# A graph-layer kernel whose one-hot rows are made two node groups ahead, in four sets, with the products of a piece between a group's first and further steps

## The chip, the cores and the metric

One Trainium2 chip, one of its cores. The time is the device time of one execution in microseconds (us); the runs shown are three executions of the kernel before, and their median is the figure that the change is compared with. TensorE does the matrix products, VectorE, ScalarE and GpSimd the element-wise work, SyncE (its queue is SPq in the profile) starts the transfers. In the profile they are PE, DVE, ACT, POOL and SP.

## The reference, cut to what matters

`x` is 3125 nodes by 256 features. 50,000 edges (`src`, `dst`, `edge_weight`), sorted by `dst`, crowd at the low node numbers, since `dst` is 3125 times the square of a uniform number.

```python
# layer 0: weighted neighbour sum, linear, residual, normalized
msgs = edge_val[:, None] * X[edge_col]
h = segment_sum(msgs, edge_row, num_segments=N) @ W.T + b
x = layernorm(x + h)
# layer 1: five rounds of mean aggregation over the same graph
agg = segment_sum(x[src], dst) / maximum(deg, 1)
out = relu((0.1 * x0 + 0.9 * agg) @ W)      # five times
x = layernorm(x + out)
```

The kernel does both layers with dense adjacency matrices: one of counts (for layer 1) and one of summed weights (for layer 0), 25 blocks of 128 nodes each way.

## The kernel before

The stretch that the change is about builds these matrices. The columns are made for 16 `dst` nodes at a time, a **group** (WIN = 16): 196 groups, 8 to a **block** of 128 nodes. The edges lie in chunks of 128. A **step** takes two chunks (q = 0, 1) and adds them to the group's counts and weights in PSUM. Each group has a **first step**, and as many **further steps** as its chunks need, none to several, in a loop whose bounds are read from a table (`bounds`).

One step on its engines (`one_step` in each engine's function):
- GpSimd writes the scalars of a chunk (`scal`, L481), once per q.
- VectorE makes, per q, the one-hot of the source's low part (`lo_rows[.., 0, :]`, L800) and of the key (`key_rows`, L802), and for q = 0 the low half of the weight rows (L806): five operations.
- ScalarE makes the high half of the weight rows for both q (L578) and the low half for q = 1 (L581): three operations.
- TensorE multiplies: counts (L1046), high weights (L1049), low weights (L1052), per q: six products of 400 columns.

When all steps of a group are in PSUM, ScalarE copies the weights (L591) and the counts (L594) out, and VectorE stores what the f16 copy of the weights lost (`weights_lo`, L788). PSUM holds two groups (`side`). Layer 0 runs a block behind: the weight columns of a finished block are transposed by DMA (L368), in 8 **pieces** of 3 or 4 blocks each, into four slots; TensorE multiplies a piece with `y` (`multiply_piece`, L1072, 9 or 12 products), and VectorE adds the result to `h` (`add_piece`, L815). `PAIRS` gives the additions of a piece: 2, 1, 2, 1, 2, 1, 2, 2, the last of them of half width, so 12 whole and one half per block.

`block_windows` orders this on each engine by hand, group by group (k in a block). Before, the rows have three sets, used by name: `_even` and `_odd` for the first steps of groups in turn, and `_further` for every further step. In turn k
- VectorE: first and further steps of group k+1, `weights_lo` of group k, the additions of piece k-3;
- ScalarE: the two copies of group k, then the rows of group k+1, first and further;
- TensorE: products of group k+1, first and further, then piece k-2;
- GpSimd: scalars of group k+1.

TensorE starts group k+1 only when group k-1 has left PSUM (`cnt_copied`, `wgt_copied`). VectorE overwrites a row set only when TensorE has used it (`rows_used`). From node block 4 on, four blocks are the body of a hardware loop that runs five times (`Fori(1, NB // TURN)`).

Two adjacency blocks live in the place of later data and are moved out and back by DMA (`adj_scratch`, L362 and L376). After this stretch come the rest of layer 0, the first normalization, and layer 1, which fills the second half of the time and is not touched.

## Time and profile before

| what | value |
|---|---|
| three runs | 1528.14, 1528.63, 1530.93 us; median 1528.63 |
| the profiled execution | 1530.2 us, of which the span of the records is 1528.4 |
| instructions in the span | 32804 |
| granted clock of TensorE, mean | 0.992 of full speed |
| group stretch (first to last L788) | 104.63 to 722.40 us |
| busy over the whole span | PE 92%, DVE 62%, ACT 40%, POOL 12% |

A profile records one execution. Times are from the start of the span. Two things must be known to read it here. An operation's record runs to the end of its last write, while the next one may start before that; so work per operation is the distance from start to start. And a wait is counted from the end of the record before, so it is short by that overlap.

### The profile page before, as it was taken

The numbers are of one execution on the slowest core, as the hardware profiler recorded it, in microseconds if no ns is written. First come the engines' busy times: TensorE is split into PE (matmuls) and PEld (weight loads), VectorE is DVE, ScalarE is ACT, GpSimd is POOL, SyncE is SP. The second block draws the span as 40 slices with busy tenths as digits, with TensorE's granted clock in tenths as the row PEclk, the third lists the DMA queues.
The fourth block names the chain that finished last, engine by engine and source line by source line (L and its number), as shares of the span: only waits on it lengthen the run. The fifth ranks groups of instructions, "written<-read, shape, count | busy, mean of one in ns | idle before, by whom it ended". The sixth has DMA issues, their size and how long they took to land.

```text
span 1528.4 us, 32804 instructions
## 1 busy us (share of the span) xinstructions
PE 1411.8 (92%) x8448; PEld 794.4 (52%) x8449; DVE 953.3 (62%) x2902; ACT 612.4 (40%) x1700; POOL 189.5 (12%) x729
## 2 busy tenths in 40 slices
PE   3777899999999999899889999999999999999996
PEld 2422455555555555555555555555555555555553
DVE  6566799999999989999876773222122221223434
ACT  1567777777767767676651111111111111110000
POOL 2422222222222211111220000000000000000000
PEclk9999999999999999999999999999999999999999
DMA  3000243333333333444340001110111101131013
GB/s 110 1 0 1 59 89 60 62 60 64 68 72 75 71 76 78 77 84 85 101 150 25 25 25 37 37 37 19 37 36 37 37 19 37 37 122 36 20 37 102
DMA packets 188833, 84.29 MB, mean 55 GB/s; under 512 B 161519, under 2 KB 187363, under 8 KB 188294
## 3 DMA queue, kind: packets, MB, share of 16 engines
q1 hardware_dynamic: 188678, 82.61, 22.6%
q8 instruction: 51, 0.84, 0.2%
q14 instruction: 104, 0.85, 0.2%
HBM read 31.85 MB, written 11.40 MB: 28 GB/s over the span
## 4 chain that ended last, share of the span: by engine, by line
PE 70%; DVE 11%; issue 8%; ACT 6%; DVEq 1%; ACTq 1%; POOLq 1%; POOL 0%; DMA 0%; SPq 0%
PE ps L1148 41%; PE ps L1049 6%; PE ps L1129 5%; PE ps L1072 5%; PE ps L1046 5%; PE ps L1052 5%; DVE h L815 4%; ACT lo_rows L578 2%; ACT wadj L591 2%; DVE lo_rows L800 2%; DVE key_rows L802 1%; DVE lo_rows L806 1%; PE ps L524 1%; ACT adj L594 1%; ACT xs L628 1%
## 5 line engine op out<-in xcount | busy, mean ns | idle before, releaser
L1148 PE MATMUL ps<-adj,xs 128*128 128x448 f16 x3500 | 673.4, 353 | 4.0 <-POOL xs L505 2.3
L1148 PEld LDWEIGHTS ps<-adj,xs 128*128 128x128 f16 x3500 | 343.1, 98 | 319.3 <-issue 5.9
L1072 PE MATMUL ps<-y,wadjT 128*128 (+2 forms) x1875 | 238.7, 273 | 11.6 <-DVE h L815 4.7
L1046 PE MATMUL ps<-key_rows,lo_rows 128*128 128x400 f16 x658 | 221.2, 336 | 26.6 <-DVE key_rows L802 20.7
L578 ACT ACTIVATE lo_rows<-lo_rows,scal 128x128 f16<-128x128 f16 x658 | 231.1, 398 | 29.6 <-DVE lo_rows L800 29.3
L1049 PE MATMUL ps<-key_rows,lo_rows 128*128 128x400 f16 x658 | 222.0, 337 | 21.2 <-ACT lo_rows L578 10.3
L957 DVE TENSOR_TENSOR mean<-ps,inv 128x448 f32<-128x448 f32 x70 | 43.6, 623 | 302.0 <-PE ps L1148 298.3
L675 ACT ACTIVATE hT<-x0T 128x448 f16<-128x448 f32 x70 | 40.4, 577 | 468.3 <-DVE x0T L959 468.3
L1052 PE MATMUL ps<-key_rows,lo_rows 128*128 128x400 f16 x658 | 220.3, 335 | 0.9
L1072 PEld LDWEIGHTS ps<-y,wadjT 128*128 128x128 f16 (+1 forms) x1875 | 173.4, 98 | 77.9 <-issue 26.9
L481 POOL TENSOR_TENSOR scal<-tab,win_key 128x4 f32 (+1 forms) x658 | 146.3, 225 | 508.9 <-ACT lo_rows L578 296.0
L802 DVE TENSOR_SCALAR key_rows<-iota_key,scal 128x400 f16<-128x400 f16 x658 | 209.2, 318 | 0.0
L815 DVE TENSOR_TENSOR h<-ps,h 128x512 f32<-128x512 f32 (+1 forms) x325 | 204.5, 660 | 6.4 <-PE ps L1072 6.4
L800 DVE TENSOR_SCALAR lo_rows<-iota_lo,scal 128x128 f16<-128x128 f16 x658 | 163.8, 249 | 54.4 <-PE ps L1052 26.8
L591 ACT ACTIVATE wadj<-ps 128x400 f16<-128x400 f32 x196 | 98.8, 504 | 157.5 <-PE ps L1052 147.1
L581 ACT ACTIVATE lo_rows<-lo_rows,scal 128x128 f16<-128x128 f16 x329 | 129.4, 393 | 0.0
L1046 PEld LDWEIGHTS ps<-key_rows,lo_rows 128*128 128x128 f16 x658 | 64.3, 98 | 106.1 <-issue 46.6
L788 DVE TENSOR_TENSOR wadj<-ps,wadj 128x400 f16<-128x400 f32 x196 | 111.5, 569 | 9.8 <-ACT wadj L591 7.7
L1049 PEld LDWEIGHTS ps<-key_rows,lo_rows 128*128 128x128 f16 x658 | 64.2, 98 | 98.7 <-ACT lo_rows L578 68.7
L970 DVE SCALAR_TENSOR_TENSOR xs<-ps,xs 128x256 f16<-128x256 f32 x100 | 42.5, 425 | 111.5 <-ACT xs L679 111.5
L594 ACT ACTIVATE adj<-ps 128x400 f32 (+1 forms) x196 | 97.5, 498 | 0.0
L1052 PEld LDWEIGHTS ps<-key_rows,lo_rows 128*128 128x128 f16 x658 | 64.3, 98 | 52.0 <-DVE lo_rows L806 10.8
(126 smaller groups left out, 754.3 us busy)
## 6 DMA issues: line engine op xcount, KB each, us to landing
x0T<-x0T_scratch SPq DMA_DIRECT2D x35, 448.0 KB, 3.9
inv<-inv_scratch SPq DMA_DIRECT2D x28, 224.0 KB, 3.9
x_scratch<-h SPq DMA_DIRECT2D x5, 640.0 KB, 3.0
x0T_scratch<-x0T_ring SPq DMA_DIRECT2D x25, 128.0 KB, 2.2
h<-x_scratch SPq DMA_DIRECT2D x1, 3200.0 KB, 10.9
h<-in_x SPq DMA_DIRECT2D x1, 3072.0 KB
wadjT<-wadj SPq DMA_TRANSPOSE x192, 2.7
adj_scratch<-adj SPq DMA_DIRECT2D x1, 1600.0 KB, 5.8
```

What stands on the lines that cost most here:

```text
L481: nc.gpsimd.tensor_tensor(out=scal[:, s, q, :], in0=tab[:, chunk + q, :], in1=win_key[:, w, :], op=ALU.subtract).then_inc(scal_ready[s][q], 1)
L578: nc.scalar.activation(rows[:, q, 1, :], rows[:, q, 0, :], ACT.Copy, scale=scal[:, s, q, 2:3]).then_inc(wh_made[s][q], 1)
L581: nc.scalar.activation(rows[:, q, 2, :], rows[:, q, 0, :], ACT.Copy, scale=scal[:, s, q, 3:4]).then_inc(wl_made[s][q], 1)
L591: nc.scalar.activation(wadj[slot][:, :, 0, bass.ds(column, WIN)], ps[:, WGT + side, 0:NB * WIN].rearrange("p (b j) -> p b j", j=WIN), ACT. ...
L800: nc.vector.tensor_scalar(rows[:, q, 0, :], iota_lo[:], scal[:, s, q, 1:2], None, ALU.is_equal).then_inc(lo_made[s][q], 1)
L802: nc.vector.tensor_scalar(key_rows[s][:, q], iota_key[:], scal[:, s, q, 0:1], None, ALU.is_equal).then_inc(key_made[s][q], 1)
L815: nc.vector.tensor_tensor(out=h[:, 2 * q:2 * q + n, :], in0=ps[:, L0B + q % 4, 0:n * D].rearrange("p (b c) -> p b c", c=D), in1=h[:, 2 * q ...
L1046: nc.tensor.matmul(ps[:, CNT + side, 0:NB * WIN], lo_rows[s][:, q, 0, :], keys, start=first, stop=True, skip_group_check=True)
L1049: nc.tensor.matmul(ps[:, WGT + side, 0:NB * WIN], lo_rows[s][:, q, 1, :], keys, start=first, stop=True, skip_group_check=True)
L1052: nc.tensor.matmul(ps[:, WGT + side, 0:NB * WIN], lo_rows[s][:, q, 2, :], keys, start=False, stop=True, skip_group_check=True).then_inc(ro ...
L1072: last = nc.tensor.matmul(to, wadjT[p % SLOTS][0:rows, b - PIECES[p][0], a, :], y[0:rows, d * 2 + c, :], start=(n == 0), stop=(n == 2))
L1148: last = nc.tensor.matmul(ps[:, AGG + n % 2 * 2 + k, 0:GW], xs[:, layer % 2, b, c, k * P:(k + 1) * P], adj[:, g * GH:(g + 1) * GH, b, :], ...
```

## The change

Each engine's turn k is now written in another order, and the first steps have four sets of rows (`SETS = 4`), set k mod 4, so that they can be made two groups ahead. The set of further steps stays a single one.
- VectorE: first step of group k+2, the additions of the piece, further steps of group k+1, `weights_lo` of group k.
- ScalarE: first rows of group k+2, the two copies of group k, further rows of group k+1.
- TensorE: first step of group k+1, piece k-2, further steps of group k+1.
- GpSimd: first scalars of group k+2, further scalars of group k+1.

The two more sets of rows take room at the start of `adj`, so three adjacency blocks instead of two are moved out, 2400 KB instead of 1600, after node block 2 instead of after node block 1; they are brought back after the last copy.

```diff
-    FURTHER = 2
+    SETS, FURTHER = 4, 4
-    AWAY = 19
+    AWAY, NAWAY = 18, 3
...
-    def all_steps(eng, pair, side, window, one_step):
-        one_step(side, eng.snap(pair + 1), eng.snap(pair + 2), None)
+    def row_set(d, k):
+        return k % SETS, d * (WPB // SETS) + k // SETS
+    def first_step(eng, d, k, one_step):
+        s, use = row_set(d, k)
+        one_step(s, eng.snap(use + 1), eng.snap(use + 2), None)
+    def further_steps(eng, window, one_step):
         with eng.If(window[0] < window[1]):
             with eng.Fori(window[0], window[1]) as step:
                 one_step(FURTHER, eng.snap(step + 1), eng.snap(step + 2), step)
...
-                if d == 1:
-                    sp.wait_ge(cnt_copied, count(cnt_copied, 2 * WPB))
-                    sp.dma_start(adj_dram, adj[:, 2 * AWAY:2 * AWAY + 4].rearrange("p h b c -> p (h b c)")).then_inc(adj_spilled, 16)
+                if d == NAWAY - 1:
+                    sp.wait_ge(cnt_copied, count(cnt_copied, NAWAY * WPB))
+                    sp.dma_start(adj_dram, adj[:, 2 * AWAY:2 * (AWAY + NAWAY)].rearrange("p h b c -> p (h b c)")).then_inc(adj_spilled, 16)
...
             # ScalarE
             def block_windows(d, place_, slot, n):
                 for k, window in enumerate(block_bounds(act, regs, d, n)):
-                    pair, side = d * (WPB // 2) + k // 2, k % 2
-                    copy_window(place_, slot, k, pair, side, window[0])
-                    weight_rows(pair + side, 1 - side, window)
+                    if still(d, k + 2):
+                        first_step(act, d, k + 2, weight_rows)
+                    copy_window(place_, slot, d, k, window[0])
+                    if still(d, k + 1):
+                        further_steps(act, window, weight_rows)
...
             # VectorE
             def block_windows(d, slot, n, before):
                 for k, window in enumerate(block_bounds(dve, regs, d, n)):
-                    pair, side = d * (WPB // 2) + k // 2, k % 2
-                    onehot_steps(pair + side, 1 - side, window)
-                    weights_lo(d * WPB + k, slot, k * WIN, side)
+                    if still(d, k + 2):
+                        first_step(dve, d, k + 2, onehot_rows)
                     if k >= 3 and before >= 1:
                         add_piece(d - 1, k - 3)
                     elif k < 3 and before >= 2:
                         add_piece(d - 2, k + 5)
+                    if still(d, k + 1):
+                        further_steps(dve, window, onehot_rows)
+                    weights_lo(d * WPB + k, slot, k * WIN, k % 2)
...
             # TensorE
             def block_windows(d, n, before):
                 for k, window in enumerate(block_bounds(pe, regs, d, n)):
-                    w = d * WPB + k
-                    window_products(w + 1, d * (WPB // 2) + k // 2 + k % 2, 1 - k % 2, window)
+                    if still(d, k + 1):
+                        first_products(d, k + 1)
                     if k >= 2 and before >= 1:
                         multiply_piece(d - 1, k - 2)
                     elif k < 2 and before >= 2:
                         multiply_piece(d - 2, k + 6)
+                    if still(d, k + 1):
+                        further_steps(pe, window, products((k + 1) % 2))
```

What the order of instructions becomes is shown at two places, both inside the hardware loop. The numbers in the names tell the sets apart: before, `lo_rows_91` is the further set and `lo_rows_55`, `lo_rows_89` are the two first sets; after, `lo_rows_95` is the further set, and `lo_rows_55`, `_89`, `_91` and `_93` are the four first sets.

VectorE before, from a further step to the additions and the next group:

```order
L800 TENSOR_SCALAR lo_rows_91<-iota_lo,scal 128x128
L802 TENSOR_SCALAR key_rows_92<-iota_key,scal 128x400
L800 TENSOR_SCALAR lo_rows_91<-iota_lo,scal 128x128
L802 TENSOR_SCALAR key_rows_92<-iota_key,scal 128x400
L806 TENSOR_SCALAR lo_rows_91<-lo_rows_91,scal 128x128
L318 REGISTER_ALU
L318 COMPARE_AND_BRANCH
L317 UNCONDITIONAL_BRANCH
L788 TENSOR_TENSOR wadj_54<-ps,wadj_54 128x25x16
L815 TENSOR_TENSOR h<-ps,h 128x512 x2
L286 TENSOR_LOAD bounds
```

VectorE after, from `weights_lo` of one group through the next turn's first step and additions to the entry of its further loop:

```order
L816 TENSOR_TENSOR wadj_54<-ps,wadj_54 128x25x16
L826 TENSOR_SCALAR lo_rows_89<-iota_lo,scal 128x128
L828 TENSOR_SCALAR key_rows_90<-iota_key,scal 128x400
L826 TENSOR_SCALAR lo_rows_89<-iota_lo,scal 128x128
L828 TENSOR_SCALAR key_rows_90<-iota_key,scal 128x400
L832 TENSOR_SCALAR lo_rows_89<-lo_rows_89,scal 128x128
L839 TENSOR_TENSOR h<-ps,h 128x512 x2
L334 REGISTER_ALU x2
L334 COMPARE_AND_BRANCH
L335 UNCONDITIONAL_BRANCH
L335 ISA
L825 REGISTER_ALU
```

The additions moved from behind `weights_lo` to between first and further step, and `weights_lo` to the end of the turn.

ScalarE before, one group, whose copies stand ahead of both kinds of rows:

```order
L591 ACTIVATE wadj_54<-ps 128x25x16
L594 ACTIVATE adj<-ps 128x25x16
L578 ACTIVATE lo_rows_55<-lo_rows_55,scal 128x128 x2
L581 ACTIVATE lo_rows_55<-lo_rows_55,scal 128x128
L317 REGISTER_ALU x2
L317 COMPARE_AND_BRANCH
L318 UNCONDITIONAL_BRANCH
L318 ISA
L578 ACTIVATE lo_rows_91<-lo_rows_91,scal 128x128 x2
L581 ACTIVATE lo_rows_91<-lo_rows_91,scal 128x128
```

ScalarE after, one group:

```order
L602 ACTIVATE lo_rows_93<-lo_rows_93,scal 128x128 x2
L605 ACTIVATE lo_rows_93<-lo_rows_93,scal 128x128
L612 REGISTER_ALU
L614 ACTIVATE wadj_54<-ps 128x25x16
L617 ACTIVATE adj<-ps 128x25x16
L334 REGISTER_ALU x2
L334 COMPARE_AND_BRANCH
L335 UNCONDITIONAL_BRANCH
L335 ISA
L602 ACTIVATE lo_rows_95<-lo_rows_95,scal 128x128 x2
L605 ACTIVATE lo_rows_95<-lo_rows_95,scal 128x128
```

The rows of a first step, now those of a later group, moved ahead of the copies; the further rows stayed behind them.

## Rows read from the trace of the kernel before

**Rows 1.** The page's first line.
```profile
span 1528.4 us, 32804 instructions
```

**Rows 2.** Engines by stretch: stretch, its length, busy us (xinstructions), granted clock.
```profile
104.63:194.31 89.68, 73.43 (x370) 31.66 (x369) 64.76 (x286) 64.36 (x189) 22.56 (x105) 1.00 0.15 38
194.31:333.44 139.13, 132.78 (x847) 76.33 (x847) 135.07 (x507) 103.92 (x316) 38.12 (x160) 1.00 0.33 63
333.44:722.40 388.96, 363.18 (x2359) 209.86 (x2357) 369.56 (x1241) 277.69 (x808) 76.77 (x349) 1.00 0.39 75
```

**Rows 3.** L800 alone in the same stretches; two of them are a step.
```profile
104.63:194.31 89.68, 26.09 (x104) 1.00 0.15 38
194.31:333.44 139.13, 39.91 (x160) 1.00 0.33 63
333.44:722.40 388.96, 86.69 (x350) 1.00 0.39 75
```

**Rows 4.** Timeline of VectorE: start, length, operation.
```profile
510.77 0.25 DVE L800 TENSOR_SCALAR lo_rows<-iota_lo,scal 128x128 f16<-128x128 f16 x1
...
511.73 0.57 DVE L788 TENSOR_TENSOR wadj<-ps,wadj 128x400 f16<-128x400 f32 x1
512.21 1.28 DVE L815 TENSOR_TENSOR h<-ps,h 128x512 f32<-128x512 f32 x2
513.40 0.25 DVE L800 TENSOR_SCALAR lo_rows<-iota_lo,scal 128x128 f16<-128x128 f16 x1
```

**Rows 5.** Waits of VectorE, stretch by stretch (us, times, longest).
```profile
DVE lo_rows L800 <- PE ps L1052: 19.0, 13, 1.8
DVE lo_rows L800 <- POOL scal L481: 5.7, 10, 0.7
...
DVE lo_rows L800 <- PE ps L1052: 3.9, 11, 0.6
...
DVE lo_rows L800 <- issue: 9.3, 4, 2.6
DVE wadj L788 <- ACT wadj L591: 7.7, 19, 1.4
```

**Rows 6.** Timeline of all engines, a group with two further steps.
```profile
157.19 0.50 ACT L591 ACTIVATE wadj<-ps 128x400 f16<-128x400 f32 x1 [0.61 <-PE ps L1052]
...
157.60 0.25 DVE L800 TENSOR_SCALAR lo_rows<-iota_lo,scal 128x128 f16<-128x128 f16 x1
...
157.98 0.69 ACT L578 ACTIVATE lo_rows<-lo_rows,scal 128x128 f16<-128x128 f16 x2
...
158.44 0.34 PE L1049 MATMUL ps<-key_rows,lo_rows 128*128 128x400 f16 x1 [0.83 <-ACT lo_rows L578]
...
158.62 0.33 PE L1052 MATMUL ps<-key_rows,lo_rows 128*128 128x400 f16 x1
...
159.90 0.33 PE L1052 MATMUL ps<-key_rows,lo_rows 128*128 128x400 f16 x1
...
160.36 0.26 DVE L800 TENSOR_SCALAR lo_rows<-iota_lo,scal 128x128 f16<-128x128 f16 x1 [1.72 <-PE ps L1052]
...
160.66 0.82 ACT L578 ACTIVATE lo_rows<-lo_rows,scal 128x128 f16<-128x128 f16 x2 [0.82 <-DVE lo_rows L800]
...
161.38 0.39 ACT L581 ACTIVATE lo_rows<-lo_rows,scal 128x128 f16<-128x128 f16 x1
```

**Rows 7.** The same view, a group without further step.
```profile
516.35 0.51 ACT L591 ACTIVATE wadj<-ps 128x400 f16<-128x400 f32 x1 [0.62 <-PE ps L1052]
...
516.88 0.57 DVE L788 TENSOR_TENSOR wadj<-ps,wadj 128x400 f16<-128x400 f32 x1 [0.26 <-ACT wadj L591]
```

**Rows 8.** Transfers: size, median us from issue to landing.
```profile
wadjT<-wadj SPq DMA_TRANSPOSE x192, 2.7
adj_scratch<-adj SPq DMA_DIRECT2D x1, 1600.0 KB, 5.8
```

**Rows 9.** GpSimd's line alone, 130 to 720 us: ns min/median/max.
```profile
L481 POOL TENSOR_TENSOR scal<-tab,win_key x584: 193/199/526, 130.3 to 718.9; 128x4 f32 x192, 128x4 f32<-128x4 bf16 x3
```

More of the change, by code:

```diff
@@ L436, in link @@
                 pool.wait_ge(pool_chain, chain[0])
-            start(pool, *scal_ready[0], *scal_ready[1], *scal_ready[2])
+            start(pool, *(s for side in scal_ready for s in side))
             nc.gpsimd.memset(dst_raw[:], FAR).then_inc(raw_cleared, 1)
@@ new lines, in first_scalars, with further_scalars @@
+            def first_scalars(d, k, chunk):
+                first_step(pool, d, k, lambda s, before, this, step: scalars(s, d * WPB + k, chunk, before))
+            def further_scalars(d, k, window):
+                further, _, chunk0, _ = window
+                shift = pool.snap(chunk0 + Q - further * Q)
+                further_steps(pool, window, lambda s, before, this, step: scalars(s, d * WPB + k, step * Q + shift, before))
+            window = load_first(pool, regs)
+            first_scalars(0, 0, window[2])
@@ L992, in _ @@
         def _(pe):
-            start(pe, turned, product, l0_done, *rows_used[0], *rows_used[1], *rows_used[2])
+            start(pe, turned, product, l0_done, *(s for side in rows_used for s in side))
             pe.wait_ge(consts_made, 8)
```

155 lines of the change are left out of this document (84 added, 71 removed).

## Prediction

> **What bounds the kernel now.** I read four views in this order: the engines by stretch, the start-to-start distances in VectorE's timeline, VectorE's waits, and then the timeline of all engines around a wait. The change touches only the stretch in which the groups are made, 104.63 to 722.40 us, which is 617.8 of the 1528.4 us [rows 1, 2]. I cut it in three at starts of `weights_lo`: **A**, 16 groups with many further steps and few additions; **B**, 40 groups with just one further step each; **C**, 139 groups, most with none.
>
> How much of it is VectorE's own work? The rows give the price from start to start: a step of five operations 0.96 us, `weights_lo` 0.48, two additions 1.19, so 0.60 each [rows 4]. I use 0.955, 0.485 and 0.60, and 0.33 for the half-width addition, so 7.53 us of additions in a full block. Half the count of L800 is the number of steps: 52, 80 and 175 [rows 3].
> - A: 52 x 0.955 + 16 x 0.485 + 8 x 0.60 = 62.2 us of 89.7. Lost 27.5.
> - B: 80 x 0.955 + 40 x 0.485 + 5 blocks x 7.53 = 133.4 of 139.1. Lost 5.7.
> - C: 175 x 0.955 + 139 x 0.485 + 17.4 blocks x 7.53 = 365.5 of 389.0. Lost 23.5.
>
> So VectorE is the bound, and not an operation of it leaves with this change. All that can be won is in the 56.7 us that it loses, and the question is what each wait waits for. In A it is TensorE's use of the further set (19.0 us in 13 waits) and GpSimd's scalars (5.7); in B TensorE again (3.9); in C four long stops with no releaser (9.3 us, 2.6 the longest), one each time the hardware loop starts over, and ScalarE's copy of the weights (7.7 us, 19 times) [rows 5]. The waits are a little less than the losses, because each is counted from the end of a record that overlaps the next.
>
> **A: from the first to the second further step.** Before, ScalarE's order is copies, first rows, further rows. VectorE starts the first further step at 157.60 and the second at 160.36, 2.76 us later, because ScalarE copies first (157.19), comes to the first rows at 157.98, and the further rows and TensorE follow from there [rows 6]. After, count from the start of VectorE's first step. ScalarE's first operation starts 0.30 us later, its third at 1.02 (160.36, 160.66, 161.38), the next could start 0.29 on (two of L578 are 0.69 long, one 0.40), at 1.31. The copies take 0.79 (157.19 to 157.98), so the further rows start at 2.10. From there TensorE needs 0.46 to L1049 and 0.18 to L1052 (157.98, 158.44, 158.62), and VectorE starts 0.46 after L1052 (159.90, 160.36): 3.20 [rows 6]. The first further step began at 0.955, so the distance is 2.25 us instead of 2.76, or less where it was less: I take 0.45 saved. That is 11 groups without additions, and one more ahead of the stretch: 5.4 us. The three groups with additions in front of the further step have the copies hidden by them; I take 0.2 each. **A gives 6.0**; bounds: 1 us if TensorE is as late as now, 8 if each group gains the whole 0.5 and GpSimd's waits shrink. The rest of A's loss stays: in the further loop each step waits for the one before, since that set is still single.
>
> **B: the further set is free in time.** VectorE waits 3.9 us for TensorE there. Between two uses of the further set VectorE does the same as before: `weights_lo`, one or two additions and a first step. What changes is when TensorE has used the set. After, VectorE's further step starts 1.56 or 2.16 us into its turn; ScalarE takes it up at 2.10 or 2.46, after its copies, and by the 1.10 us above (0.46 + 0.18 + 0.46) the set is free at 3.20 or 3.56. The next further step comes a whole turn later (2.99 or 3.59 by own work), at 4.55 at the earliest. **B gives 5.7**, the whole loss; bounds 0 and 5.7. What hides the products is that TensorE gets first steps that were ready a turn ago; if it can't keep up, it is rival 1.
>
> **C: one wait goes, another comes.** The four stops of the hardware loop stay: 9.3 + 4 x 0.09 = 9.7. The other 13.8 us are waits for ScalarE's copy, because the copy waited for the further or first products just made. After, these products are a turn old. But the copy of group k now stands behind the first rows of group k+2, which VectorE makes in the same turn. The earliest copy starts at 1.31 after VectorE's first step starts, and L788 starts 0.53 after the copy (516.35, 516.88) [rows 6, 7]: 1.84. With its own 0.485 a turn can't be shorter than 2.33 us. A turn without a further step has 0.955 + 0.485 + 0.60 = 2.04 with one addition and 2.64 with two. Only those with one addition lose, 0.29 each. 175 steps in 139 groups leave 36 further ones, so 103 groups without; 3 of 8 pieces have one addition: 39 groups, 11.3 us. **C gives 13.8 - 11.3 = 2.5**; bounds: 13.8 if ScalarE is quicker than that, and a loss if it is slower (rival 2).
>
> **What else moves.** The register and branch instructions are fewer, and lie behind 0.5 us and longer operations on VectorE. The move of three blocks out is 1.5 x 5.8 = 8.7 us instead of 5.8, and now the transposes of node block 2 stand behind it on SyncE's queue: landing at 8.7 + 2.7 = 11.4 us [rows 8]. TensorE wants the first piece after two turns of about 3.34 us (a B block's 26.7 over 8) and a first step of 1.0: 7.7. It is 3.7 us late, once, and VectorE feels what TensorE can't make up within a turn or two. I take **1 us lost**; bounds 0 and 3.7. The way back in (7 us before, perhaps 10 after) starts while TensorE still has node block 24's pieces and ends before its first use; I take nothing for it, and 2 us if that cover is gone.
>
> Sum: 6.0 + 5.7 + 2.5 - 1.0 = 13.2 us. From the profiled execution's 1530.2 that is 1517.0; its own time is 1.6 above the median of the runs, 1528.6, so I forecast 1515.4 us.
>
> **Rivals.**
> 1. *TensorE becomes the bound in B.* For it: its modelled busy time in B is 132.8 of 139.1 us, as much as VectorE's work [rows 2]. Against: two products start 0.18 apart while each record is 0.33 or 0.34 long [rows 6], so the true load is nearer 80 x 6 x 0.17 = 82 us and the pieces. If it is so, B gives nothing and C a little less: 1528.6 - 7 = 1521.6.
> 2. *ScalarE's copy comes later than 1.31* (the slower side). Between its first rows and the copy stand register instructions and two waits. If they, or a late start of the first rows, delay the copy by z, each of the 39 groups loses z more, and beyond z = 0.31 the other 64 groups without further step too. Everything else gains 25.5 - 11.3 - 1.0 = 13.2, so the point is where 39 z + 64 (z - 0.31) = 13.2: z = 0.32. At z = 0.5: 19.5 + 12.2 - 13.2 = 18 slower, 1547; at 0.4, 8 slower, 1537. Against: before, ScalarE's operations behind one another start 0.29 apart with such instructions among them [rows 6].
> 3. *GpSimd takes time from VectorE.* Its operation is 199 ns, but up to 526 in places [rows 9], while the VectorE step beside it keeps 0.96 [rows 4]; so today GpSimd is the one that gives way. After, its scalars are made earlier, at other moments, and may be first. If each of the 392 scalar operations of first steps held VectorE up by 0.035, the gain would be gone: 1529. The nearest row says that VectorE loses nothing.
>    The Trainium skill ("SBUF — State Buffer", section "Who interferes with whom") says that VectorE in its two-port modes and GpSimd share one pair of ports under an exclusive lock, and whoever issues first has it for the whole instruction. By that rule each such operation could cost VectorE up to its 0.2 us. This trace agrees that they get in each other's way, by the 526 ns, and shows GpSimd as the loser.
> 4. *The move out stalls TensorE for all of its 3.7 us, and the further steps of that block with it*: 1518.
>
> **How the numbers follow.** The forecast case (waits in A and B go, C by the 2.33 us floor, with the copy up to 0.1 earlier or later) 0.60, its own range 1510 to 1520. Rival 1: 0.12. Rival 4: 0.05. Rival 3: 0.05, half of it within 0.2%. Rival 2: 0.18, of which 0.04 is still faster, 0.03 within 0.2%, and 0.11 slower. Faster by more than 0.2% (below 1525.6; 0.2% is about what a measurement of this kernel can tell from no change): 0.60 + 0.12 + 0.05 + 0.01 + 0.04 = 0.82, less 0.02 for the unpriced; same 0.08; slower 0.12. The range 1507 to 1526 leaves out the slower rival and a C that gains all.
>
> **What the profile after would show.** Right: about the same busy time on VectorE; no wait for TensorE's L1052 counterpart in B; in groups without a further step and with one addition, a wait of `weights_lo` for the copy and a turn of 2.3 us, and none in those with two; in A 2.2 us from the first to the second further step; four stops of 2 to 2.6 us as before; the stretch some 13 us shorter, and the rest as long as now. Wrong: copies that start later than 1.4 us behind VectorE's first step; distances within a VectorE step above 0.96; TensorE with no wait at all in B; a wait for the transposes above 4 us; or a clock of 0.5 granted after stops where it was full before.

## The result, and the profile after

The changed kernel takes 1525.89 us (median of 20 runs, 1523.71 to 1527.9), the kernel before 1530.1 us beside it (20 runs, 1528.14 to 1531.75): a ratio of 0.9972, 95% interval 0.9965 to 0.9978. That is 4.2 us or 0.28% faster. I had forecast 1515.4, 13.2 us of gain. The time lies just inside my range of 1507 to 1526, but two thirds of the gain are missing, and the question is where they are.

The stretch table after the change, cut at the starts of the same 1st, 17th, 57th and 196th `weights_lo`, with a last row for all that follows. Columns as in [rows 2]: stretch, length, busy us of PE, PEld, DVE, ACT and POOL with instructions, granted clock, DMA share, GB/s.

```profile
span 1524.5 us, 32664 instructions
```

```profile
104.86:192.97 88.11, 72.74 (x379) 33.30 (x378) 66.02 (x286) 66.38 (x189) 22.71 (x105) 1.00 0.14 26
192.97:326.89 133.92, 126.69 (x852) 80.46 (x852) 133.57 (x506) 115.75 (x321) 35.95 (x160) 1.00 0.41 79
326.89:721.06 394.17, 346.02 (x2359) 223.11 (x2357) 369.14 (x1233) 295.15 (x799) 73.67 (x345) 0.98 0.40 74
721.06:1524.50 803.44, 778.45 (x4504) 439.08 (x4501) 319.50 (x656) 122.55 (x267) 19.12 (x25) 0.99 0.16 49
```

Against [rows 2]: A took 89.68 and takes 88.11; B 139.13 and 133.92; C 388.96 and **394.17**. B gave what it should. A gave a quarter. C, which should have given 2.5, costs 5.2. Behind the groups (806.00 before, 803.44 after) 2.6 us are won that I had not counted. With a start 0.2 later that is the 3.9 us between the spans.

VectorE's waits in the same three stretches (us, times, longest), to be held against [rows 5]; the stretch changes at each "...":

```profile
DVE lo_rows L826 <- POOL scal L497: 18.1, 24, 1.1
DVE lo_rows L826 <- PE ps L1077: 3.8, 3, 1.4
...
DVE lo_rows L826 <- issue: 0.2, 1, 0.2
...
DVE lo_rows L826 <- issue: 14.3, 13, 3.1
DVE wadj L816 <- ACT wadj L614: 6.8, 35, 1.0
DVE wadj L816 <- issue: 1.6, 1, 1.6
DVE key_rows L828 <- issue: 1.4, 2, 1.0
DVE h L839 <- PE ps L1103: 0.8, 2, 0.6
```

In A the wait for TensorE went as forecast, from 19.0 us to 3.8, and a wait for GpSimd's numbers grew, from 5.7 to 18.1. In B nothing is left. In C the waits with no releaser, the loop's, went from 9.3 us in 4 to 17.3 us in 16. I read where they are in VectorE's timeline. First one loop-back of the kernel before, then the same one of the kernel after (start, length, operation, idle time before):

```profile
454.56 0.56 DVE L788 TENSOR_TENSOR wadj<-ps,wadj 128x400 f16<-128x400 f32 x1
455.05 1.28 DVE L815 TENSOR_TENSOR h<-ps,h 128x512 f32<-128x512 f32 x2
458.35 0.25 DVE L800 TENSOR_SCALAR lo_rows<-iota_lo,scal 128x128 f16<-128x128 f16 x1 [2.02 <-issue]
```

```profile
447.03 0.56 DVE L816 TENSOR_TENSOR wadj<-ps,wadj 128x400 f16<-128x400 f32 x1
450.50 0.25 DVE L826 TENSOR_SCALAR lo_rows<-iota_lo,scal 128x128 f16<-128x128 f16 x1 [2.90 <-issue]
...
451.46 0.68 DVE L839 TENSOR_TENSOR h<-ps,h 128x512 f32<-128x512 f32 x1
453.73 0.57 DVE L816 TENSOR_TENSOR wadj<-ps,wadj 128x400 f16<-128x400 f32 x1 [1.59 <-issue]
```

Before, one halt at a loop-back (2.0 to 2.6 us). After, a longer one (2.8 to 3.1 us) and then, here six operations on, a second. Such a second halt stands behind three of the four loop-backs, of 0.95, 1.59 and 0.48 us; behind the fourth VectorE waits 0.98 us for ScalarE's copy. I count the loss of the group that holds the loop-back by own work, as in the prediction: in the kernel before the four groups lose 9.7 us (2.4 each), in the kernel after 16.4 (4.1 each).

The longer halts have a second price. TensorE idles behind the one above and is then granted less clock:

```profile
454.41 0.49 PE L1071 MATMUL ps<-key_rows,lo_rows 128*128 128x400 f16 x1 [3.12 <-DVE wadj L816]
```

```profile
444.00:454.00 10.00, 5.73 (x36) 3.27 (x36) 5.51 (x21) 4.83 (x13) 1.60 (x8) 1.00 0.40 69
454.00:464.00 10.00, 9.59 (x59) 6.17 (x60) 10.00 (x36) 7.62 (x21) 1.74 (x8) 0.83 0.21 41
468.00:478.00 10.00, 9.09 (x65) 5.72 (x62) 9.69 (x32) 7.49 (x20) 2.01 (x10) 1.00 0.40 79
```

A mean of 0.83 over 10 us is a third of it at 1.2 GHz instead of 2.4. VectorE is busy all through that row, so here it cost nothing that can be seen.

Now A. This is VectorE and GpSimd in one of the groups there: first the step from first to second further step, then the start of the next group:

```profile
136.20 0.25 DVE L826 TENSOR_SCALAR lo_rows<-iota_lo,scal 128x128 f16<-128x128 f16 x1
...
138.11 0.20 POOL L497 TENSOR_TENSOR scal<-tab,win_key 128x4 f32 x1 [2.33 <-ACT lo_rows L602]
138.38 0.26 DVE L826 TENSOR_SCALAR lo_rows<-iota_lo,scal 128x128 f16<-128x128 f16 x1 [1.14 <-POOL scal L497]
138.54 0.20 POOL L497 TENSOR_TENSOR scal<-tab,win_key 128x4 f32 x1 [0.23 <-ACT lo_rows L605]
...
139.41 0.57 DVE L816 TENSOR_TENSOR wadj<-ps,wadj 128x400 f16<-128x400 f32 x1
...
139.97 0.43 POOL L497 TENSOR_TENSOR scal<-tab,win_key 128x4 f32 x2 [1.24 <-issue]
140.28 0.26 DVE L826 TENSOR_SCALAR lo_rows<-iota_lo,scal 128x128 f16<-128x128 f16 x1 [0.30 <-POOL scal L497]
```

The further steps begin at 136.20 and 138.38, 2.18 us from one to the next. I had forecast 2.25 for the distance, and nine of the ten groups at the head of A have 2.00 to 2.19 there, one 2.49; before it was 2.14 to 2.81. So the distance was right. But GpSimd's next numbers, those of the first step two groups on, come only at 139.97, after 1.24 us of its own register work, and VectorE waits for them. It is so in every second group, where GpSimd also loads the next word of bounds (once 1.77 us); in the groups between, the pause is 0.37 us. So five of the ten groups take 28.7 us instead of 31.1, 0.48 less each as forecast, and the five between them 31.2 instead of 30.7. The last six groups, with one more addition in them than before (0.6 us), take 28.2 for 27.9.

The groups between lack their gain for two reasons. GpSimd's lateness starts their first steps 1.35 us later in all. And their distance from first to second further step was shorter already before (2.41 us in the mean, against 2.71 in the others), so that it fell by 0.21 each and not by 0.45.

### The profile page after: what moved, and what is told of

Its sections match the earlier page's. It is cut to its first block, busy times and chain, and to the rows that moved or that the text cites. A ratio compares the mean times of both kernels' runs of the same rounds, so it can differ in the third digit from the quotient of the medians.

```text
span 1524.5 us, 32664 instructions
## 1 busy us (share of the span) xinstructions
PE 1385.1 (91%) x8442; PEld 810.7 (53%) x8443; DVE 952.0 (62%) x2897; ACT 643.5 (42%) x1697; POOL 185.4 (12%) x727
## 4 chain that ended last, share of the span: by engine, by line
PE 55%; DVE 21%; issue 12%; ACT 6%; DVEq 4%; POOLq 1%; POOL 1%; DMA 0%; ACTq 0%; SPq 0%
PE ps L1183 41%; DVE h L839 6%; PE ps L1164 5%; DVE lo_rows L826 5%; DVE key_rows L828 3%; PE ps L1103 2%; DVE lo_rows L832 2%; DVE wadj L816 2%; DVEq L293 2%; ACT lo_rows L602 2%; PE ps L1071 1%; PE ps L1077 1%; ACT wadj L614 1%; PE ps L1074 1%; PE ps L549 1%
## 5 line engine op out<-in xcount | busy, mean ns | idle before, releaser
L602 ACT ACTIVATE lo_rows<-lo_rows,scal 128x128 f16<-128x128 f16 x656 | 256.5, 400 | 150.7 <-DVE lo_rows L826 149.4
L1077 PE MATMUL ps<-key_rows,lo_rows 128*128 128x400 f16 x656 | 221.1, 337 | 3.1 <-DVE lo_rows L832 1.8
L1103 PEld LDWEIGHTS ps<-y,wadjT 128*128 128x128 f16 (+1 forms) x1875 | 181.8, 98 | 66.6 <-issue 21.6
L497 POOL TENSOR_TENSOR scal<-tab,win_key 128x4 f32 (+1 forms) x656 | 142.1, 219 | 501.8 <-ACT lo_rows L605 324.3
L826 DVE TENSOR_SCALAR lo_rows<-iota_lo,scal 128x128 f16<-128x128 f16 x656 | 161.2, 246 | 52.6 <-POOL scal L497 31.2
L1071 PEld LDWEIGHTS ps<-key_rows,lo_rows 128*128 128x128 f16 x656 | 64.0, 98 | 140.2 <-issue 65.9
L605 ACT ACTIVATE lo_rows<-lo_rows,scal 128x128 f16<-128x128 f16 x328 | 126.8, 387 | 0.0
L1077 PEld LDWEIGHTS ps<-key_rows,lo_rows 128*128 128x128 f16 x656 | 64.4, 98 | 62.9 <-DVE lo_rows L832 19.1
L614 ACT ACTIVATE wadj<-ps 128x400 f16<-128x400 f32 x196 | 94.8, 484 | 2.5 <-PE ps L1077 2.2
L707 ACT ACTIVATE xs<-ps 128x256 f16<-128x256 f32 x100 | 38.4, 384 | 120.8 <-PE ps L1164 120.8
```

The lines of the kernel that those rows point to most:

```text
L497: nc.gpsimd.tensor_tensor(out=scal[:, s, q, :], in0=tab[:, chunk + q, :], in1=win_key[:, w, :], op=ALU.subtract).then_inc(scal_ready[s][q], 1)
L602: nc.scalar.activation(rows[:, q, 1, :], rows[:, q, 0, :], ACT.Copy, scale=scal[:, s, q, 2:3]).then_inc(wh_made[s][q], 1)
L605: nc.scalar.activation(rows[:, q, 2, :], rows[:, q, 0, :], ACT.Copy, scale=scal[:, s, q, 3:4]).then_inc(wl_made[s][q], 1)
L826: nc.vector.tensor_scalar(rows[:, q, 0, :], iota_lo[:], scal[:, s, q, 1:2], None, ALU.is_equal).then_inc(lo_made[s][q], 1)
L1071: nc.tensor.matmul(ps[:, CNT + side, 0:NB * WIN], lo_rows[s][:, q, 0, :], keys, start=first, stop=True, skip_group_check=True)
L1077: nc.tensor.matmul(ps[:, WGT + side, 0:NB * WIN], lo_rows[s][:, q, 2, :], keys, start=False, stop=True, skip_group_check=True).then_inc(ro ...
```

## The experiments

### The loop-backs: written out, and moved

Are the halts the loop's? I wrote the loop out, in both kernels. The edit is the same in each (and `TURN = 4` becomes `TURN = NB - 1`):

```diff
-            with dve.Fori(1, NB // TURN) as turn:
+            for turn in range(1, NB // TURN):
```

on ScalarE, VectorE and TensorE. In the changed kernel:

> The changed kernel with the loop over turns of 4 blocks written out on ScalarE, VectorE and TensorE, so that there is no loop-back but those of the further steps. If the four halts (16.4 us in all in the changed kernel's trace) come from loop-backs alone they go: about 1510 us. Rival: code that runs straight on must be fetched too, and halts come at other places: above 1518.

In the kernel before:

> The kernel before with the same loop written out. Its four halts (9.7 us in all) go: about 1520 us, 10 us above the changed kernel written out in the same way, since the rest of the forecast's terms then stand alone. Rival (the change gives little besides the halts): both within 5 us of each other.

Measured: 1505.38 us (ratio to the kernel before 0.9844, 0.983 to 0.9857) and 1520.54 us (0.9938, 0.9925 to 0.9952). Written out, the change is worth **15.2 us**, where it is worth 4.2 with the loop kept. The loop-backs cost the kernel before 10 us and the changed kernel 20.5. Stretch C of both, the changed kernel first:

```profile
326.52:699.33 372.81, 338.88 (x2359) 221.38 (x2357) 366.86 (x1232) 294.86 (x799) 75.94 (x345) 1.00 0.47 79
```

```profile
332.36:712.82 380.46, 357.70 (x2360) 209.48 (x2358) 369.30 (x1241) 277.86 (x808) 77.36 (x349) 1.00 0.41 77
```

C falls from 394.17 to 372.81, by more than the four halts: some ten shorter pauses "for issue" of 0.2 to 0.5 us went with them. So the loop costs the changed kernel 11 us more than the kernel before, and these are the 11 us that the change did not bring.

Which engine's? I wrote it out on VectorE alone.

> The changed kernel with the loop over turns written out on VectorE alone; ScalarE and TensorE keep their loop-backs. Theory (VectorE's own loop-backs cost the 16.4 us): within 3 us of the 1505.4 us of all three written out. Rival (ScalarE's loop-backs halt as long, and VectorE's lower halves then wait for its copies): four waits of 1 to 3 us stay, 1509 to 1517 us.

1512.77 us (0.9892, 0.9876 to 0.9907). VectorE has no halt of its own left. ScalarE has (its timeline, at the first loop-back), and VectorE then waits for its copies (VectorE's waits in the same part):

```profile
351.75 0.69 ACT L602 ACTIVATE lo_rows<-lo_rows,scal 128x128 f16<-128x128 f16 x2 [2.85 <-issue]
```

```profile
DVE wadj L816 <- ACT wadj L614: 11.1, 36, 2.5
```

The rival holds: 7 of the 20 us stay, ScalarE's loop-backs above all, which lie under VectorE's as long as that has its own. TensorE's idle time for issue at the same place is 1.1 us.

Why are the halts dearer after the change? I counted in the two programs where VectorE's loop begins: at its instruction 988 before, at 1005 after. I moved it with increments of an unused semaphore:

```diff
             start(dve, lo_split, z_lo, wgt_copied, l0_added)
+            for _ in range(128):
+                dve.sem_inc(pad_sem, 1)
```

> The changed kernel with 128 semaphore increments put ahead of VectorE's first instruction, in its idle time at the start: nothing is changed but the place of its loop in the program. Counted in the program, the loop of 4 blocks then starts at VectorE's instruction 1133 instead of 1005. Theory one (the place of the code): the second halt behind each of the four loop-backs comes from code that is not fetched in time 19 instructions behind the loop's start; moved by 128 it goes, the four turns lose 2.4 us each as before the change instead of 4.1, the time falls by 5 to 7 us to about 1519. Rival (the new order itself makes the loop's start dearer): the time stays at 1526.

> The kernel before with 17 semaphore increments ahead of VectorE's first instruction, so that its loop starts at instruction 1005, where that of the changed kernel starts, instead of 988. Theory one (the place of the code): each loop-back now loses 4.1 us instead of 2.4, the time rises by 5 to 7 us to about 1536. Rival (the new order makes the loop's start dearer): the time stays at 1530.

1535.83 us (1.0041, 1.0028 to 1.0055) and 1533.53 us (1.0023, 1.0013 to 1.0032). The 128 increments are not free: the first `weights_lo` starts at 114.22 instead of 104.86. So I compare the stretch of the groups. With 128 it takes 614.1 us against 616.2, the loop-back groups lose 3.9 each instead of 4.1: nearly nothing, against theory one. With 17 in the kernel before it takes 621.4 against 617.8, and the loop-back groups lose 3.5 each instead of 2.4: 4.5 us in all. A second halt has appeared behind three of its four loop-backs, of 1.29, 0.73 and 1.50 us. So the place does count, though by less than the 4.1 each and 1536 us that theory one wanted, and yet 128 made no difference. Both hold if what counts is the place within blocks of code of 128 instructions or a part of that.

> The changed kernel with 111 semaphore increments ahead of VectorE's first instruction: its loop then starts at instruction 1116, which stands to the blocks of 128 instructions as the loop of the kernel before did (988), where the increments of 128 left it where it was in such a block. Theory (the place of the code sets the second halt, in blocks of at most 128 instructions): the halts of 0.95 and 1.59 us behind the loop-backs go, the stretch from VectorE's first to its last lower half of the groups takes 3 to 5 us less than the 616.2 us of the changed kernel, and the start is some 8 us later, as 128 increments made it 9.4 us later. Rival (the place does nothing, the 3.6 us that 17 increments cost the kernel before were something else): the stretch stays within 1.5 us of 616.2.

1527.65 us (0.9986, 0.9977 to 0.9995), with a start 7.9 us later. The group stretch takes 609.1 us, 7.1 less than the changed kernel's; the loop-back groups lose 3.1 each. As expected: no second halt is left. Then a place that I took to be 1 behind the end of a block, and, when that missed its expectation by 11 us, one 20 further on:

> The changed kernel, its loops kept, with 20 increments ahead of VectorE's first instruction: the loop starts at instruction 1025, 1 behind a block's start where it stood 19 ahead of one (a start 36 ahead of one took 7.1 us from the stretch of the groups). Theory (what counts is how soon behind the loop's start the next block of code is entered): the second halts go as well and the stretch of the groups takes 608 to 611 us instead of 616.2. Rival (the gain of 111 increments came from another cause): 614 or more.

> The changed kernel, its loops kept, with 40 increments ahead of VectorE's first instruction: the loop starts at instruction 1045. The four places so far: 988 and 1116 gave one halt of about 3 us a loop-back (3.1 us lost), 1005 and 1133 a second one behind it (3.9 to 4.1 us), 1025 one of 5.5 to 6.3 us (6.0 us). Theory (a block of code ends a few instructions behind 1025, the count leaving out what stands ahead of the program, and a loop that starts just ahead of such an end halts for two blocks): at 1045 the end lies behind it, and a loop-back loses 3.0 to 3.3 us, the stretch of the groups takes 608 to 611 us. Rival (the loss grows with the place's number in some other way, or varies from build to build): 614 or more.

1532.92 us (1.0013, 1.0004 to 1.0022) and 1522.35 us (0.9939, 0.9926 to 0.9953). VectorE's waits in C, with 20 increments and with 40:

```profile
DVE lo_rows L830 <- issue: 23.1, 4, 6.2
```

```profile
DVE lo_rows L830 <- issue: 12.5, 4, 3.4
```

| increments | loop starts at | lost in a loop-back group | group stretch | median |
|---|---|---|---|---|
| none | 1005 | 4.1 us, two halts | 616.2 us | 1525.9 |
| 20 | 1025 | 6.0 us, one of up to 6.25 | 621.9 us | 1532.9 |
| 40 | 1045 | 3.3 us, one | 610.4 us | 1522.4 |
| 111 | 1116 | 3.1 us, one | 609.1 us | 1527.7 |
| 128 | 1133 | 3.9 us, two halts | 614.1 us | 1535.8 |

(In the kernel before: 988 one halt, 2.4 us; 1005 two, 3.5 us. "Two halts" means that a second one follows behind some of the four loop-backs.) One account fits all seven kernels: a block of code ends a little behind 1025, and again 128 further on. A loop that starts shortly ahead of such an end halts once for the block of its start and again for the next, the sooner the more; one that starts behind it halts once. In its four loop-back groups the same loop with the same instructions loses 12.6 to 24.0 us by where it stands, and 40 increments that do nothing make the kernel 3.5 us faster by the medians. I have seen six places only, one program for each kernel and place, and that a block's end lies where I put it is worked out from them, not read. The increments also start the groups 0.8 to 9.4 us later, but the losses don't follow that: 6.0, 3.3, 3.1 and 3.9 us a loop-back with starts 0.8, 2.2, 7.9 and 9.4 us later. And the loop's end moves in the code with its start; no run tells the two apart.

The Trainium skill ("Runtime: NRT & Kernel Launch", "Instruction fetch mechanics") says that an engine streams its code in 16 KiB blocks of 256 instructions, and that a taken branch out of the window it holds forces a fetch. The second agrees with these halts, which are gone with the loop. If the start's place in such a block is what counts, the spacing does not: starts 128 apart behaved alike here, in one kernel (1005 and 1133, two halts) and across the two kernels (988 and 1116, one halt each). Whether the spacing is really finer, or the place of the loop's end counts too, stays open.

One piece stays: at the good places a loop-back still loses 3.1 to 3.3 us and lost 2.4 before. I suspected the additions. Before the change they stand last ahead of the loop-back, and might run inside the halt. So I put them back there, in that one group:

```diff
+                    behind = last and k == WPB - 1
-                    if k >= 3 and before >= 1:
+                    if k >= 3 and before >= 1 and not behind:
                         add_piece(d - 1, k - 3)
...
                     weights_lo(d * WPB + k, slot, k * WIN, k % 2)
+                    if behind:
+                        add_piece(d - 1, k - 3)
```

> As a_pad40 (loop at 1045, 3.3 us lost a loop-back, halts of 2.9 to 3.4 us), but in the last group ahead of a loop-back the two additions stand behind the lower half of the weights, where all of them stood before the change. Theory (a loop-back takes a fixed time from the last instruction handed to VectorE, and what is still queued there runs inside it; before the change that was 1.2 us of additions, after it 0.5 us of lower half): the halts in the trace fall to 1.9 to 2.6 us, the loss of a turn by 0.5 to 0.8 us less what the lower half now waits for ScalarE (up to 0.85 us, so the whole time may not move: 1519 to 1523). Rival (the halt starts when VectorE is empty, whatever was queued): they stay at 2.9 to 3.4 us and the time does not fall.

1524.18 us (0.996, 0.9947 to 0.9974), 1.8 above the kernel that it is to be compared with. At the first loop-back:

```profile
349.85 1.28 DVE L843 TENSOR_TENSOR h<-ps,h 128x512 f32<-128x512 f32 x2
354.17 0.25 DVE L830 TENSOR_SCALAR lo_rows<-iota_lo,scal 128x128 f16<-128x128 f16 x1 [3.04 <-issue]
```

The halts stay at 2.9 to 3.1 us. That theory falls, and the last 0.7 to 0.9 us of each loop-back, some 3 us in all, stay open. (Only VectorE's loop was moved by itself; the places of ScalarE's and TensorE's loops in their own code were never varied.)

### Each half of the change alone

Both on the written-out kernel, so that no loop disturbs them. First the places of the pieces as before, four sets and first steps two ahead kept (the same on TensorE with `multiply_piece`):

```diff
-                    if k >= 3 and before >= 1:
-                        add_piece(d - 1, k - 3)
...
                     if still(d, k + 1):
                         further_steps(dve, window, onehot_rows)
                     weights_lo(d * WPB + k, slot, k * WIN, k % 2)
+                    if k >= 3 and before >= 1:
+                        add_piece(d - 1, k - 3)
...
```

> The changed kernel with the blocks written out, but with the products of a piece behind the further steps and the additions behind the lower half of the weights, as before the change; four sets and first steps two ahead stay. If the sets two ahead carry the gain: about 1508 us. If the place of the pieces carries it (they let TensorE and VectorE meet with work between them): about 1515 to 1520.

Then first steps one ahead on GpSimd, ScalarE and VectorE (on ScalarE behind the copy, as before the change; TensorE's order stays), the pieces left between first and further steps:

```diff
-                    if still(d, k + 2):
-                        first_step(dve, d, k + 2, onehot_rows)
+                    if still(d, k + 1):
+                        first_step(dve, d, k + 1, onehot_rows)
```

> The changed kernel with the blocks written out, its first steps made one group ahead as before the change, but products and additions of a piece still between first and further steps. If the place of the pieces carries the gain: about 1508 us. If the sets two ahead carry it: 1515 to 1520 us, and slower than 1520 where the additions between first and further steps now hold up the rows that TensorE waits for.

1584.4 us (1.0358, 1.0344 to 1.0372) and 1581.43 us (1.034, 1.0326 to 1.0354). Both expectations missed by far: each half alone costs over 60 us against the 1520.5 of neither, and both together gain 15. Waits of the first kernel in C, VectorE and then TensorE:

```profile
DVE wadj L816 <- ACT wadj L614: 76.3, 101, 1.0
...
PE ps L1071 <- ACT adj L617: 34.9, 41, 1.3
```

and TensorE's of the second, in B and in C:

```profile
PE ps L1069 <- ACT lo_rows L600: 42.9, 39, 1.1
...
PE ps L1069 <- ACT lo_rows L600: 55.7, 100, 1.1
```

Two ahead alone: in a thin group VectorE comes to `weights_lo` 0.96 us after its first step began, the copy behind ScalarE's new rows is not there before 1.8, and 0.85 us are lost in every thin group, by own work 85.5 us in 101 of them, whether they have one addition or two. It is the floor of 2.33 us from the prediction, without the additions that cover it. Pieces between alone: the rows of the first step are then made in the same turn in which TensorE wants them, and it waits for ScalarE's part of them in every group or nearly (39 times in the 40 groups of B, 100 times in C). By own work B loses 37 us and C 42. The two edits are one.

### The floor of the thin groups

```diff
-                    if still(d, k + 2):
-                        first_step(act, d, k + 2, weight_rows)
                     copy_window(place_, slot, d, k, window[0])
+                    if still(d, k + 2):
+                        first_step(act, d, k + 2, weight_rows)
```

> The changed kernel with the blocks written out (1505.4 us), and ScalarE copies a group's products out before it makes the rows of the first step two groups on, where it did so behind them. Theory (the floor of 2.33 us of the thin groups with one addition is ScalarE's copy behind its rows, 8.0 us lost in 33 groups): it goes, and the time falls by 5 to 9 us to about 1498. Rival one: the copy then waits for TensorE instead and the rows of the next first step come late: no gain, or a loss of some us. Rival two: other waits of VectorE fill the place: gain below 2 us.

1501.42 us (0.9813, 0.9799 to 0.9826). B and C:

```profile
192.61:329.77 137.16, 126.59 (x841) 78.95 (x841) 134.79 (x506) 104.47 (x317) 34.39 (x160) 1.00 0.40 78
329.77:694.89 365.12, 336.65 (x2369) 223.37 (x2368) 363.62 (x1232) 288.79 (x803) 77.06 (x345) 1.00 0.47 80
```

In C the 33 groups with one addition lose nothing instead of 8.0 us; 7.7 us are won. In B, where each group has a further step, 3.6 us are lost: there the copy waits for TensorE's products (L614 for L1077, 32.6 us in the 40 groups) and holds up the rows behind it. The theory holds, and so does half of rival one. So I took each order where it is better, the copy first from block 7 on (`d < 7` and `d >= 7` around the two places):

> The changed kernel with the blocks written out, ScalarE's copy ahead of the rows two groups on from block 7 on and behind them before it. The copy ahead took 7.7 us from the last 139 groups (372.8 to 365.1) and gave 3.6 us back in the 40 groups before them (133.6 to 137.2). If both stretches keep their better order: 1505.4 less 7.7, about 1498. Rival (the end of the groups is not the end of the chain, as the copy ahead gave 4.0 us of its 4.4): 1500 or more.

```profile
105.77:193.83 88.06, 72.72 (x379) 33.31 (x378) 66.06 (x287) 66.35 (x189) 22.75 (x105) 1.00 0.13 26
193.83:327.39 133.56, 127.16 (x852) 80.16 (x852) 133.45 (x507) 115.08 (x321) 35.25 (x160) 1.00 0.41 79
327.39:691.37 363.98, 335.13 (x2359) 222.22 (x2357) 363.42 (x1233) 288.04 (x800) 75.86 (x345) 1.00 0.48 81
```

1496.15 us (0.9779, 0.9766 to 0.9793). By own work B loses 0.1 us and C 0.0: over 179 groups VectorE is all but never late. What it still loses is in A.

### What holds A

Is it the numbers that GpSimd writes over? Two slots for them, by the parity of the further step, read and written on three engines in this way (GpSimd waits for the use before last):

```diff
-        return scal[:, s, q, n:n + 1]
+        at_ = eng.snap((eng.snap(step & 1) + FURTHER).with_bounds(min_val=FURTHER, max_val=FURTHER + 1))
+        return scal[:, bass.ds(at_, 1), q, n:n + 1].rearrange("p o f -> p (o f)")
```

> The changed kernel with the blocks written out, and GpSimd's numbers for the further steps in two slots by turns, so that it can make those of a step while ScalarE still reads those of the step before. In the changed kernel's first 16 groups VectorE waits 18.1 us for these numbers and loses 25.3 us in all; further steps behind one another stand 1.74 us apart. Theory (GpSimd's numbers hold the dense groups): steps come 0.2 us nearer, down to where TensorE's last product frees the rows, 3 to 6 us less than 1505.4. Rival (the rows in one set are held by TensorE just as long): the waits change their name and the time stays within 1 us; two more instructions a step on three engines can make it up to 3 us slower.

1506.34 us (0.9843, 0.9829 to 0.9856), no gain. VectorE's waits in A:

```profile
DVE lo_rows L841 <- PE ps L1092: 14.1, 13, 2.2
DVE lo_rows L841 <- POOL scal L510: 9.0, 7, 1.4
```

The wait changed its name, as the rival had it: a part of GpSimd's went back to TensorE. The first steps that GpSimd had made late now start on time, 0.48 to 0.49 us behind `weights_lo`, but the distance from first to second further step grew to 2.26 us and more in nine of the ten groups, and A takes 88.9 us. With that edit on top of the last kernel:

> Both of these edits together: if each does what it does alone the gains add up, about 1494 us if the two slots give 4 us, 1498 if they give nothing.

1497.92 us (0.9788, 0.9774 to 0.9801): 1.8 slower than without it. Then two sets of rows as well, `lo_rows` and `key_rows` of the further steps with a second place each and chosen by the same parity on four engines; VectorE waits for the use before last, and for the room four blocks are moved out instead of three:

```diff
+                if step is not None:
+                    before = dve.snap(before - 1)
...
+        return lo_rows[s][:, bass.ds(slot, 1), q, n, :].rearrange("p o c -> p (o c)")
```

> The changed kernel with the blocks written out and ScalarE's copy ahead of the rows from block 7 on (1496.2 us), and now two sets of rows and numbers for the further steps, used by turns; the number of blocks whose counts are moved out grows from three to four for their room. Theory (the 25.2 us that VectorE loses in the first 16 groups are the round trip of one further set over VectorE, ScalarE and TensorE, 1.74 to 1.81 us a step against 0.955 of work): further steps come at TensorE's 1.0 to 1.2 us, and the first 16 groups take 8 to 14 us less than 88.1. Rival (GpSimd's own pace of 1.7 us from one step's numbers to the next's holds them, which neither rows nor slots change): at most 3 us less. Second rival: the added register work on four engines eats it.

1488.82 us (0.9724, 0.971 to 0.9737). A takes 77.2 us instead of 88.1, and VectorE's waits there are:

```profile
DVE lo_rows L864 <- issue: 7.0, 17, 0.5
DVE lo_rows L864 <- PE ps L1116: 2.4, 3, 1.1
DVE lo_rows L864 <- POOL scal L527: 0.3, 1, 0.3
```

So the single further set held A (with its numbers doubled too; two sets of rows with one slot of numbers were not run). Its steps behind the second further one were 1.74 to 1.81 us apart and are mostly 1.55. That is still above the 0.955 of work; most of what VectorE waits now has no releaser but issue, and what GpSimd's own pace adds I have not taken apart. Behind A the kernel gave back 4.2 us in B and 3.0 in C. To find whose that is, the slots by turns in the first two blocks alone:

> The two sets of rows and numbers for the further steps used by turns in the first two blocks alone, one set after them; the rest as in the kernel with two sets everywhere (1488.8 us). That kernel took 10.8 us from the first 16 groups (88.1 to 77.2) and gave back 4.2 us in the next 40 and 3.0 us in the last 139. Theory (the register work and the slots chosen at run time, 0.46 us of issue ahead of a step, are what was given back): all stretches keep their better time, 1488.8 less 7 is about 1482. Rival (what was given back comes from moving out four blocks instead of three, or from TensorE): 1487 or more.

1485.27 us (0.9702, 0.9688 to 0.9717), the fastest kernel of this study: 3% below the kernel before. The theory is half right. C is back (364.2), so its 3.0 us were the run-time slots. B is not (137.4): there TensorE waits once for a transposed piece behind the larger move out, and is granted less clock behind the wait (0.50, which is 1.2 GHz, from 240 to 244 us). The one group around it loses 3.4 of the 4.0 us that B loses. The kernel's transfers, the waits around 240 us, and that stretch:

```profile
adj_scratch<-adj SPq DMA_DIRECT2D x1, 3200.0 KB, 10.2
...
PE ps L1156 <- DMA wadjT<-wadj: 2.1, 1, 2.1
...
240.00:244.00 4.00, 3.60 (x16) 2.31 (x17) 1.64 (x4) 0.59 (x2) 0.40 (x2) 0.50 0.96 128
```

Three blocks (2400 KB, 7.6 us) gave no such wait in the changed kernel. That the fourth block is the cause is read from these rows; four blocks with one further set were not run.

## Why the prediction was wrong

What each term of the sum measured, in us of the spans' 3.9 with loops and 14.6 written out:

| term | forecast | with loops | written out |
|---|---|---|---|
| A | 6.0 | 1.6 | 1.6 |
| B | 5.7 | 5.2 | 5.8 |
| C, loop-back groups | 0 | -6.7 | 0 |
| C, the rest | 2.5 | 1.5 | 7.7 |
| move out | -1.0 | not seen | not seen |
| behind the groups | 0 | 2.6 | 1.1 |
| start | 0 | -0.2 | -1.5 |
| sum | 13.2 | 3.9 | 14.6 |

That the measured time lies inside the range of 1507 to 1526 is luck: the loss in the loop that took most of the gain is in none of the range's terms.

- **"The four stops of the hardware loop stay: 9.7"** is the step that failed. They are 16.4 us, and with the short pauses in the same loop bodies the loop costs the changed kernel 10.7 us more than the kernel before by the spans, and 13.4 us more over the group stretch. The runs at five places show that about half of it is no property of the new order: at the places 1045 and 1116 the groups take 5.8 and 7.1 us less with the same instructions. Why the rest comes with the new order (halts of 2.9 us where they were 2.3, and the short pauses) is open. I named each halt by its line and never asked what it waited for, so I took its length as given, although "no releaser" is a question and not an answer. I had "a clock of 0.5 granted after stops where it was full before" among the signs of a wrong forecast; it came, as a companion of the longer halts.
- **A, 6.0.** The mechanism was right: 2.18 us from first to second further step where I had 2.25, and 0.48 a group won where I had 0.45, in every second group. Mis-sized were two things. I took the distance before from one group (2.76 us) and its gain for all, while in the other half of the groups it was 2.41 in the mean and the gain 0.21. And I priced what comes next too low. I let "GpSimd's waits shrink" stand as a bound and priced its register work at nothing. When VectorE comes 0.5 us sooner, GpSimd's 1.24 or 1.77 us between a further and a first step is late in the other half of the groups. A gave 1.6, or 2.2 by own work, since an addition moved into it. That GpSimd is late is read from the trace; the run in which its numbers came on time was no faster, and only the second set of rows shortened A.
- **B, 5.7**: right, the whole loss went (5.7 to 0.5 with loops, 0.1 written out). Rival 1 is out: TensorE did not bind.
- **C.** The floor of 2.33 us was right in size: 0.28 a group lost in thin groups with one addition (0.24 written out) where I had 0.29. There are 33, not 39; I had taken three in eight of all thin groups, and the further steps do not fall evenly. Written out, this part of C gave 7.7 for 2.5: the floor cost 8.0 and not 11.3, the waits that went were 15.1 and not 13.8, and the rest is 1.3 of work that moved over the stretch's borders, less 0.8 lost elsewhere. So the right sum of the written-out kernels (14.6 for 13.2) is in part two misses of opposite sign, A too high by 4.4 and C too low by 5.2.
- **The move out, -1.0**: three blocks cost nothing. With four, TensorE waits for 2.1 us, which is rival 4's wait one block further on.
- Rival 2 (ScalarE's copy later than 1.31 us) did not come to pass in the change. It came in full where the additions did not cover it, 0.85 us a thin group. Rival 3: steps of VectorE stay at 0.95 to 0.96 us, and GpSimd costs by being late, not by the port.
- Behind the groups 2.6 us were won with the loop and 1.1 written out. I have no experiment on them.

## What to carry to other kernels

A halt at a hardware loop-back belongs in the sum as a term with its own uncertainty, because any edit ahead of the loop moves it in the code: here the same loop's restarts cost 12.6 to 24.0 us by its place, and writing it out was worth more than twice the change itself. Try a few idle instructions ahead of the loop before believing that an order is good or bad. When a wait is shortened, look at who is second, and read its distance from operation to operation, register work included, not its busy time. And two edits that cover each other's cost (rows made two ahead, additions under which the copy hides) can't be judged one by one: each alone was 4% slower, both were 1% faster.

## What the runs showed of the hardware

- A loop-back halted VectorE for 2.0 to 3.5 us, up to 6.25 us from a bad place, and ScalarE for 2.2 to 2.9 us (in the kernel before and in the one with only VectorE's loop written out). A second halt of 0.2 to 1.6 us can follow some operations later. It comes in the kernels whose loop starts at 1005 or 1133 and not at 988, 1045 or 1116.
- 128 increments of a semaphore at VectorE's start made the first `weights_lo` 9.4 us later, 73 ns each if none of them was hidden (an estimate).
- GpSimd needed 0.37 us of register work between its numbers for a further and for the next first step, and 1.13 to 1.77 us where it loads a word of bounds there, against 0.2 us for the operation itself.
- Addresses chosen at run time in a step of two sets cost VectorE up to 0.5 us of issue a step where they were not covered.
